# First attention of a two-layer decoder: splits in quarter pieces, two banks shared by turn and output in the last units, input loaded ahead of the mask

### What is the reference?

```python
def _L0_attn_ref(x, wq, wk, wv, wo):      # 16 heads of 128, 4 key/value heads, values of 32
    q = (x @ wq).reshape(B, S, N_HEAD, DQK)
    k = (x @ wk).reshape(B, S, N_KV_HEAD, DQK)
    v = (x @ wv).reshape(B, S, N_KV_HEAD, DV)
    ...
    q = apply_rope(q, cos, sin)
    k = apply_rope(k, cos, sin)
    ...
    scores = jnp.einsum('bhqd,bhkd->bhqk', q, k) / np.sqrt(DQK)
    scores = scores + mask[None, None, :, :]          # window of 128, and the first 64 keys
    attn = jax.nn.softmax(scores, axis=-1)
    out = jnp.einsum('bhqk,bhkd->bhqd', attn, v)
    ...
x = _layernorm(x + _L0_attn_ref(x, L0_attn_wq, L0_attn_wk, L0_attn_wv, L0_attn_wo), axis=-1)
x = _layernorm(x + _L0_xattn_ref(x, ctx_2048, mask_BxS2_bk0), axis=-1)
...
```

### What was edited?

The context's splits, which were one instruction for each piece, become four, one for each query tile of a unit, and the low halves go one unit later. The weights' high half is written behind query tile 1 and the low half behind tile 3, and the output weights go in four quarters over units 24 to 27. In the last units turn and output both take banks 0 and 1 in turn. At the start the last two parts of the input are loaded ahead of the mask, the fourth projection goes ahead of the second half of the value tiles, and the splits of the weights move forward. The next group's weights are loaded ahead of the context's pieces. The row of the cross attention's mask is made in two parts.

```diff
-    def split_lo(self, dve, i):
-        dve.wait_ge(self.ct_hi, i + 1)
-        self.c.nc.vector.scalar_tensor_tensor(out=self.part(self.low, i), in0=self.stage[i % 2][:], scalar=XS,
-                                              in1=self.part(self.high, i), op0=ALU.mult, op1=ALU.subtract).then_inc(self.ct_lo, 1)
+    def split_hi(self, act, i, k=None):
         act.wait_ge(self.piece_in[i % 2], 16 * (i // 2 + 1))
+        high, stage = self.part(self.high, i, k)
+        self.c.nc.scalar.activation(high, stage, ACT.Copy, scale=XS).then_inc(self.ct_hi, KD if k is None else 1)
+
+    def split_lo(self, dve, i, k=None):
+        dve.wait_ge(self.ct_hi, KD * (i + 1) if k is None else KD * i + k + 1)
+        high, _ = self.part(self.high, i, k)
+        low, stage = self.part(self.low, i, k)
+        self.c.nc.vector.scalar_tensor_tensor(out=low, in0=stage, scalar=XS, in1=high, op0=ALU.mult,
+                                              op1=ALU.subtract).then_inc(self.ct_lo, KD if k is None else 1)
...
         def z_turn_bank(t):
-            return 0 if t < QT else 2 + t % 2
+            return t % 2 if t < QT else 2 + t % 2
 
         def output_bank(t):
-            return 1 if t < QT else t % 2
+            return t % 2
...
-            for to, name in ((cos, "c_cos"), (sin, "c_sin"), (mask, "c_mask0")):
+            for to, name in ((cos, "c_cos"), (sin, "c_sin")):
                 sp.dma_start(to[:], c.inp[name]).then_inc(const_in, 16)
-            sp.dma_start(c.ident[:], c.inp["c_ident"]).then_inc(ident_in, 16)
             turned_input(2)
             turned_input(3)
+            sp.dma_start(mask[:], c.inp["c_mask0"]).then_inc(mask_in, 16)
+            sp.dma_start(c.ident[:], c.inp["c_ident"]).then_inc(ident_in, 16)
...
             for g in range(1, KVH):
+                load(g)
                 for i in (2 * g - 2, 2 * g - 1) if g < 3 else ():
                     after.load(sp, i)
-                load(g)
...
                 if t == QT:
                     pe.wait_ge(z_out, N)
                     pe.wait_ge(max_done, QT * N)
-                need(pe, zt_lo, t if t < QT else t - 1)
+                if t < QT:
+                    need(pe, added, t - 1)
+                else:
+                    pe.wait_ge(zt_lo, t - 1)
...
             def output(t):
+                if t == 0:
+                    pe.wait_ge(wo_lo, KD)
                 pe.wait_ge(zt_lo, t + 1)
-                need(pe, added, t if t < QT else t - 1)
+                need(pe, added, t - 1)
...
-            for n in range(3):
+            for n in range(4):
                 whole(n)
             for t in range(QT, NT):
                 value_tile(t)
-            whole(3)
...
-                if u in AHEAD:
-                    after.split_hi(act, AHEAD.index(u))
+                    if u in AHEAD:
+                        after.split_hi(act, AHEAD.index(u), qt)
...
             weights(0, 1)
-            dve.wait_ge(const_in, 48)
+            weights(0, 2)
+            dve.wait_ge(const_in, 32)
             cosines(0)
-            weights(0, 2)
+            weights(0, 3)
             cosines(1)
             turned_input(2)
             turned_input(3)
-            weights(0, 3)
             cosines(2)
+            weights(0, 4)
             for t in range(QT, NT):
                 value_part(t)
-            weights(0, 4)
+            dve.wait_ge(mask_in, 16)
...
-                for hh in {1: (0,), 2: (1,), 3: (2,), 4: (3,), 5: (4,)}.get(u % U, ()) if u < N - U else ():
-                    weights(u // U + 1, hh)
+                    if u < N - U and 0 < u % U <= REP + 1 and qt % 2:
+                        (weights_high if qt == 1 else weights_low)(u // U + 1, u % U - 1)
+                    if u - 1 in AHEAD:
+                        after.split_lo(dve, AHEAD.index(u - 1), qt)
+                    if N - U <= u < N - U + KD and qt % 2:
+                        (output_weights_high if qt == 1 else output_weights_low)(u - N + U)
...
-                if u in AHEAD:
-                    after.split_lo(dve, AHEAD.index(u))
-                if u == U:
-                    after.mask_row(dve)
-                if u == N - 4:
-                    output_weights()
+                if u - U in AHEAD[B:]:
+                    after.mask_row(dve, AHEAD.index(u - U) - B)
```

More of the change, by code:

```diff
@@ L2056, in load @@
         b, n = divmod(i, self.PIECES)
-        need(sp, self.ct_lo, i - 1)
+        need(sp, self.ct_lo, KD * (i - 1))
         src = self.c.inp["ctxT"][b][:, n * self.W:(n + 1) * self.W].rearrange("(k p) s -> p k s", p=P)
@@ L2062, in load_mask, with part, mask_row @@
         sp.dma_start(self.m32[:], self.c.inp["mask"].partition_broadcast(P)).then_inc(self.m_in, 16)
-    def part(self, parts, i):
+    def part(self, parts, i, k):
         b, n = divmod(i, self.PIECES)
-        return parts[b][:, :, n * self.W:(n + 1) * self.W]
-    def split_hi(self, act, i):
+        rows = slice(None) if k is None else slice(k, k + 1)
+        return parts[b][:, rows, n * self.W:(n + 1) * self.W], self.stage[i % 2][:, rows, :]
+    def split_hi(self, act, i, k=None):
         act.wait_ge(self.piece_in[i % 2], 16 * (i // 2 + 1))
-        self.c.nc.scalar.activation(self.part(self.high, i), self.stage[i % 2][:], ACT.Copy, scale=XS).then_inc(self.ct_hi, 1)
-    def split_lo(self, dve, i):
-        dve.wait_ge(self.ct_hi, i + 1)
-        self.c.nc.vector.scalar_tensor_tensor(out=self.part(self.low, i), in0=self.stage[i % 2][:], scalar=XS,
-                                              in1=self.part(self.high, i), op0=ALU.mult, op1=ALU.subtract).then_inc(self.ct_lo, 1)
-    def mask_row(self, dve):
+        high, stage = self.part(self.high, i, k)
[6 more added lines that the diff above has]
+                                              op1=ALU.subtract).then_inc(self.ct_lo, KD if k is None else 1)
+    def mask_row(self, dve, b):
         dve.wait_ge(self.m_in, 16)
-        self.c.nc.vector.tensor_scalar(self.mrow[:], self.m32[:].bitcast(U8)[0:1], 1.0, -NEG, ALU.subtract, ALU.mult).then_inc(self.m_done, 1)
-        self.c.nc.vector.memset(self.ones[:], 1.0).then_inc(self.m_done, 1)
+        self.c.nc.vector.tensor_scalar(self.mrow[:, b:b + 1, :], self.m32[:].bitcast(U8)[0:1, b:b + 1], 1.0, -NEG, ALU.subtract,
+                                       ALU.mult).then_inc(self.m_done, 1)
+        if b == 0:
+            self.c.nc.vector.memset(self.ones[:], 1.0).then_inc(self.m_done, 1)
 def phase_attn0(c, after, **end):
@@ L2172, in phase_attn0 @@
         zero = sb("zero", [P, D], F32)
-        wq_in, wk_in, wv_in, wo_in, const_in = sem("wq_in"), sem("wk_in"), sem("wv_in"), sem("wo_in"), sem("const_in")
+        wq_in, wk_in, wv_in, wo_in, const_in, mask_in = [sem(name) for name in ("wq_in", "wk_in", "wv_in", "wo_in", "const_in", "mask_in")]
         wv_hi, wv_lo, wo_hi, wo_lo = sem("wv_hi"), sem("wv_lo"), sem("wo_hi"), sem("wo_lo")
@@ L2259, in _ @@
             nc.gpsimd.memset(Vl[:, :, :, DV:VW], 0.0).then_inc(ones_done, 1)
-            pool.wait_ge(const_in, 48)
+            pool.wait_ge(const_in, 32)
             for u in range(-2, N):
@@ L2376, in _ @@
             values(N - 1)
-            pe.wait_ge(wo_lo, 1)
             for t in (QT, QT + 1):
@@ L2483, in _, with weights_high @@
         def _(dve):
-            def weights(g, hh):
+            def weights_high(g, hh):
                 if hh < 2:
@@ L2489, in weights, with weights_low @@
                 nc.vector.tensor_scalar(wh[:, g % 2, hh], src, WS, None, ALU.mult).then_inc(w_hi, 1)
+            def weights_low(g, hh):
+                src = wk32[:] if hh == 0 else wq32[:, :, (hh - 1) * DQK:hh * DQK]
                 dve.wait_ge(w_hi, (REP + 1) * g + hh + 1)
@@ L2523, in outputs, with output_weights_high, output_weights_low, weights @@
                                         rinv[:, u % 2, :].unsqueeze(2).broadcast_to([P, QT, DV]), ALU.mult).then_inc(z_out, 1)
[L2525 to L2529, removed]
+            def output_weights_high(k):
+                if k == 0:
+                    dve.wait_ge(wo_in, 16)
+                nc.vector.tensor_scalar(woh[:, k, :], wo32[:, k, :], WS, None, ALU.mult).then_inc(wo_hi, 1)
+            def output_weights_low(k):
+                dve.wait_ge(wo_hi, k + 1)
+                nc.vector.scalar_tensor_tensor(out=wol[:, k, :], in0=wo32[:, k, :], scalar=WS, in1=woh[:, k, :],
                                                op0=ALU.mult, op1=ALU.subtract).then_inc(wo_lo, 1)
+            def weights(g, hh):
+                weights_high(g, hh)
+                weights_low(g, hh)
             def z_part(t):
@@ L2682, in store_turned @@
             def store_turned(b):
-                sp.wait_ge(ct_lo, PIECES * (b + 1))
+                sp.wait_ge(ct_lo, KD * PIECES * (b + 1))
                 for n, part in enumerate((CTh, CTl)):
@@ L2724, in scores @@
                 b = t // QT
-                pe.wait_ge(ct_lo, PIECES * (b + 1))
```

(3 more changed lines are left out.)

### What does the profiler show before the change?

The page is one execution under the profiler, slowest core; times in us unless marked ns, Lnnn a source line. Parts: engine busy times, 40 slices in busy tenths (PEclk is TensorE's granted clock), DMA queues, the critical chain, the costliest instruction groups (busy, mean ns, idle before and its releaser), DMA issues. The chain is left out here.

```text
span 2081.4 us, 35510 instructions
## 1 busy us (share of the span) xinstructions
PE 1906.6 (92%) x12632; PEld 1173.5 (56%) x12632; DVE 1324.1 (64%) x2571; ACT 1080.8 (52%) x2127; POOL 640.1 (31%) x558
## 2 busy tenths in 40 slices
PE   7889879899999999989999999997888877999998
PEld 4556544478887788745445454453555542455553
DVE  6777666566566665667567485668899847454333
ACT  4777644343333433346456263563889973344333
POOL 4666501133334333221102010010666730222220
PEclk9999989999999999999999999996899868999999
DMA  6100016121110112114011100004500013666433
GB/s 215 47 26 2 1 47 212 52 68 51 50 47 29 46 41 71 47 53 113 21 41 42 40 20 0 1 1 96 116 2 3 3 42 137 197 181 173 122 67 96
DMA packets 107535, 136.31 MB, mean 65 GB/s; under 512 B 8408, under 2 KB 65880, under 8 KB 107376
## 3 DMA queue, kind: packets, MB, share of 16 engines
q1 hardware_dynamic: 100672, 118.66, 18.4%
q0 software_dynamic: 6720, 15.73, 3.9%
HBM read 108.28 MB, written 22.87 MB: 63 GB/s over the span
## 5 line engine op out<-in xcount | busy, mean ns | idle before, releaser
L1113 POOL TENSOR_TENSOR wl<-stage,wh 128x512 fp32r<-128x512 f32 x80 | 116.0, 1475 | 252.1 <-DVE wh L1108 252.1
L2944 POOL TENSOR_TENSOR PTl<-P,PTh 128x512 f16<-128x512 f32 (+2 forms) x160 | 148.6, 936 | 125.3 <-ACT PTh L3068 122.9
L1701 POOL TENSOR_TENSOR Zl<-z,Zh 128x512 f16<-128x512 f32 x32 | 51.2, 1600 | 415.9 <-ACT Zh L1861 415.9
L3067 ACT ACTIVATE P<-PS 128x512 f32<-128x512 f32 (+3 forms) x256 | 144.2, 563 | 46.4 <-PE PS L3012 43.4
L77 PE MATMUL PS<-XTh,wh 128*128 128x512 f16 x416 | 160.0, 385 | 4.7 <-PEq L130 2.8
L79 PE MATMUL PS<-XTh,wl 128*128 128x512 f16 x416 | 159.9, 384 | 0.0
L78 PE MATMUL PS<-XTl,wh 128*128 128x512 f16 x416 | 159.9, 384 | 0.0
L3068 ACT ACTIVATE PTh<-PS 128x512 f16<-128x512 f32 (+3 forms) x256 | 146.0, 570 | 0.0
L3084 DVE TENSOR_REDUCE M<-PS 128x1 f32<-128x640 f32 (+3 forms) x128 | 127.0, 1011 | 4.4 <-PE PS L2996 4.4
L1351 ACT ACTIVATE h<-PS,bup 128x512 f32<-128x512 f32 x64 | 44.0, 688 | 147.3 <-PE PS L79 146.5
L3012 PE MATMUL PS<-QS,KS 98*128 98x512 f16 (+3 forms) x256 | 101.3, 397 | 18.4 <-ACT PTh L3068 14.2
(11 more groups left out here) (377 smaller groups left out, 5854.1 us busy)
## 6 DMA issues: line engine op xcount, KB each, us to landing
stage<-in_ffn_W SPq DMA_DIRECT2D x18, 1024.0 KB, 5.3
stage<-in_ffn_Wg SPq DMA_DIRECT2D x9, 1024.0 KB, 5.4
stage<-in_ffn_Wup SPq DMA_DIRECT2D x16, 512.0 KB, 3.9
stage<-in_ffn_Wdn SPq DMA_DIRECT2D x16, 512.0 KB, 3.7
wq<-in_attn_wq SPq DMA_DIRECT2D x4, 1024.0 KB, 7.8
stage<-in_ctxT SPq DMA_DIRECT2D x8, 512.0 KB, 6.7
C<-in_ctx SPq DMA_DIRECT2D x8, 512.0 KB, 8.2
stage<-in_ffn_Wsw SPq DMA_DIRECT2D x16, 256.0 KB, 3.5
```

The source lines that it names most:

```text
L1113: self.c.nc.gpsimd.tensor_tensor(self.piece(self.low[q], ch), self.piece(self.stage, ch), plain(self.piece(self.high[q], ch)), ALU.subtrac ...
L2944: ops.tensor_tensor(PTl[:, (CT * n + kt) % RING, cols], P32[:, (CT * n + kt) % SLOTS, cols], PTh[:, (CT * n + kt) % RING, cols], ALU.subtr ...
L3067: nc.scalar.activation(P32[:, i % SLOTS, cols], c.PS[:, 4 + i % 2, cols], ACT.Exp, scale=SC)
```

### How fast was the old version?

| what | value |
|---|---|
| time, median of three runs | 2078.2 us (2075.65 to 2080.7) |
| time of the profiled execution | 2083.16 us |
| span of the profiled execution | 2081.4 us |
| TensorE busy over the span | 1906.6 us (92%) |
| VectorE, ScalarE, GpSimd busy over the span | 64%, 52%, 31% |
| TensorE busy, 40 to 78 us | 35.02 of 38 us |
| TensorE busy, 78 to 94 us (context split at units 6 and 7) | 13.21 of 16 us, granted clock 0.89 |
| TensorE busy, 132 to 146 us (context split at units 14 and 15) | 12.56 of 14 us |
| TensorE busy, 146 to 236 us | 85.13 of 90 us |
| TensorE busy, 236 to 246 us (output weights split) | 5.94 of 10 us, granted clock 0.92 |
| TensorE busy, 262 to 285 us | 16.27 of 23 us, granted clock 0.86 |

### What was predicted before the run?

TensorE was taken to set the pace in the first attention (first 300 us), idle only in short waits for VectorE. Gains summed to 17 us, less 3 us, left 14 us: 2064 us predicted, range 2057 to 2073 us.

### What happened to the run time?

Run time went down by 1.1%.

The changed kernel took 2055.36 us (median of four, 2050.33 to 2058.11), the kernel before 2079.45 us beside it: a ratio of 0.9888, with a 95% interval of 0.9872 to 0.9904. That is 23.3 us faster. The same kernel measured again gave 0.9899 (0.9885 to 0.9913), 21.0 us on the same base. The forecast was 2064 us, with 2057 us as its lower end.

The account below looks back on a forecast made before the run.

Parts of the forecast that it names:

- The discount of 3 us for waits that move on: Whole first attention: 3 us taken off the 17 us sum for waits that move on, leaving 14 us.
- The start: TensorE's 2.5 us wait for the input's low halves: input loaded ahead of mask, fourth projection fills the gap; 1.5 us gained.
- The feared late mask: Slower case: late mask and added instructions keep VectorE behind in every unit, ending at 2084 us; chance of slower 0.02.
- the whole splits were the waits of the transposes: Stretches splitting context and output weights: transposes wait 13.2 us on VectorE's whole splits; quarters gain 9 us.
- the banks' waits go almost whole: Last two units: second turn and second output product wait 3.4 and 3.6 us; two banks gain 5.5 of 7.0 us.
- a new wait of the third and fourth turn for the additions: Last two units: with two banks these turns wait for the additions, so 5.5 of 7.0 us is counted.
- The weights' splits: The weights' splits spread over the quarters: perhaps 1 us gained.

### Why was the prediction wrong?

The forecast was 14 us faster, as a sum of 17 us and a discount of 3 us; 23.3 us were measured, and 21.0 us when the same kernel was measured again. Both lie clear of 14 us. The direction and the places were right. The main cause of the faster time is that TensorE no longer waits while VectorE is held by whole splits, or by its own wait for ScalarE ahead of them. That gave 7.9 us for the context's splits, 2.4 us for the output weights', 1.8 us for the groups' weights' and 3.3 us at the start. Two banks in turn took away 6.4 us of waits in the last two units, and the mask's row gave 1.0 us back. That makes 20.8 us, found by undoing each part alone and reading where each unit begins. The forecast had 9, 1, 1.5, 5.5 and minus 3 us for the same things (the 9 us for context and output weights together), so every term was too cautious. The two that were furthest off are the failed steps.

- **The discount of 3 us for waits that move on is the first failed step.** It rested on no row. What was given back is 1.0 us for the mask's row; the 1.7 us that a quarter of the output weights costs beside GpSimd, and the new wait of 2.1 us at the start, are already in the parts above. The waits of the transposes fell from 13.2 to 5.0 us over the stretches that hold the splits and did not come back elsewhere, and the parts added up: the two banks brought 6.5 us to the kernel before and 6.4 us to the changed one.
- **The start was mis-sized, and in part for a wrong reason: this is the second failed step.** It was put at 1.5 us, as part of TensorE's wait of 2.5 us for the input, and laid to an earlier load and to a fourth projection that fills the gap. It brought 4.0 us at the first maximum, and 3.3 us when the units run. The loads put back alone left the first maximum at 28.47 us in one trace and 31.53 us in another; kernels with the new order of loads and of work ranged from 28.0 to 31.3 us, so nothing is seen of the loads. The order of work put back alone, VectorE's splits and the fourth projection together, brought the first maximum to 32.50 us. The distance from VectorE's split of the third input part to its first row maximum was 11.7 us in every trace with the old order and 7.7 us in nearly every one with the new. Which share is the projection's was not tried. What the forecast left out stands in the trace of the kernel before: beside the input, TensorE waited 1.9 us there for the low halves of the weights. In the traces at full clock that row is 3.1 us with the old order and gone with the new one, and all waits of TensorE up to unit 2 fell from 7.4 to 3.9 us. The feared late mask, which was to end at 2084 us, did not come: VectorE did not wait for it.
- **That the whole splits were the waits of the transposes** was right, and its size of 9 us a little small: undone, the context cost 7.9 us and the output weights 2.4 us. Whether the length of a block or the wait for the other engine counted was not asked. With whole splits whose low half comes one unit later only 2.3 us were lost, although the blocks were as long as before. So 5.6 of the 7.9 us go back to VectorE's wait for ScalarE's copy (2.33 us, ahead of a 2.10 us block), and quarters were worth 2.3 us.
- **That the banks' waits go almost whole** was right. Turn and output, which each owned one bank in the last two units, had 7.0 us of waits; 5.5 us were forecast, and with one bank each put back alone the marks lost 6.4 us. What was forecast as a new wait of the third and fourth turn for the additions did not show; only 0.9 us on a split stayed.
- **The weights' splits** were put at 1 us and brought 1.8 us, 0.6 us in each of three groups.

The sum of 20.8 us is near the second measurement and inside the interval of the first (20.0 to 26.6 us). Between the traces of the two kernels the last unit ends 22.6 us earlier. Of these, 2.8 us are that third input split, which began at 23.25 us in one trace and 20.42 us in the other; that start scattered from 20.4 to 23.8 us whatever the order. The units themselves gained 16.4 us, while the parts undone make 17.5 us: undone alone, a part can cost a little more than it did in the kernel before. Nothing was needed from the later stages. They took 1791.9 to 1802.6 us in the traces, and TensorE was busy for 1660.1 to 1670.0 us of that with the same number of instructions: the longer they took, the longer its own work took, and the granted clock was 0.96 or 0.95. What sets that from trace to trace is not shown.

### What carries over to other kernels?

Where a pacing engine is idle only in short waits, list them with the unit they stand in and ask for each what the releasing engine did just before. If it waited for a third engine there, try a lag of one unit first: here that brought 5.6 us, and cutting the work into quarters 2.3 us. Measure each part with the start of one instruction that recurs in every unit, which here told parts of 0.6 us apart, where four to six timed runs left 3 us or more to either side. At a start, list every wait of the pacing engine and not the one that the change is meant for, and do not take a share off a sum of waits unless a row says where they will come back. After moving a piece, look for the wait in which it had been hidden.

### What did the runs show of the hardware?

VectorE instructions took longer when they began while a GpSimd instruction was under way. With two inputs in SBUF it was 1.72 us instead of 0.68 us for a 128x512 split that began 0.10 us behind a GpSimd addition of 1.27 us, and 2.17 us instead of 1.22 us for a 128x1024 one of the kernel before:

```profile
83.76 2.17 DVE L2074 SCALAR_TENSOR_TENSOR CTl<-stage,CTh 128x1024 f16<-128x1024 f32 x1 [2.26 <-ACT CTh L2070]
...
83.58 1.27 POOL L2248 TENSOR_TENSOR r<-t,t 128x512 f32<-128x512 f32 x1
```

It began 0.18 us behind the addition and ended 1.08 us behind its end. The Trainium skill, in SBUF — State Buffer, section SBUF: two separate sides, says that a VectorE operation with two SBUF inputs and a GpSimd operation that reads SBUF exclude each other for a whole instruction, whichever starts first. The trace agrees: the rest of the addition plus the instruction's own shortest time is 1.85 and 2.31 us, against 1.72 and 2.17 us. An instruction with one input did it too: the half row of the mask took 0.67 us alone and 1.72 us when it began 0.09 us behind an addition of 1.27 us. A block of VectorE beside GpSimd is therefore longer than its work, and a quarter is not safe from it either: of the four output quarters one took 1.72 us, and moved two units earlier one of them did so again.

TensorE's granted clock fell in some stretches with long waits, and what it cost can be read. These rows are units 14 to 16 of the kernel before, of the kernel before with the two banks alone, which has the same code there, and of the changed kernel (stretch and its length, then TensorE, weight loads, VectorE, ScalarE and GpSimd busy, granted clock, DMA share, GB/s):

```profile
138.06:161.16 23.10, 19.11 (x196) 12.69 (x197) 16.32 (x46) 17.50 (x34) 14.21 (x12) 1.00 0.14 48
```

```profile
135.65:159.03 23.38, 20.67 (x196) 13.30 (x197) 16.37 (x47) 17.62 (x34) 14.21 (x12) 0.93 0.14 48
```

```profile
126.19:146.22 20.03, 19.26 (x198) 12.70 (x197) 16.46 (x52) 17.58 (x40) 14.64 (x12) 1.00 0.14 50
```

With the same splits and a granted clock of 0.93 instead of 1.00, TensorE was busy for 1.6 us more and the units took only 0.3 us longer, and its time without work fell from 4.0 to 2.7 us: the slower matmuls fill time in which it would have waited. So the pair's loss of 3.1 us against the changed kernel is the waits and not the clock. In the two units around the whole split of the output weights the clock counted for more: they took 14.69 us at 0.88 in the kernel before and 15.48 us at 0.78 with the two banks alone, against 11.02 us at 1.00 in the changed kernel:

```profile
235.25:249.94 14.69, 10.04 (x111) 7.26 (x109) 11.16 (x31) 10.15 (x22) 7.73 (x7) 0.88 0.01 2
```

```profile
233.08:248.56 15.48, 11.42 (x115) 8.73 (x114) 11.15 (x30) 10.19 (x22) 7.72 (x7) 0.78 0.01 2
```

```profile
222.47:233.49 11.02, 9.04 (x115) 7.09 (x116) 7.53 (x29) 10.15 (x22) 7.75 (x7) 1.00 0.01 2
```

The kernel with the output weights whole again ran there at 0.78 too and took 15.47 us, so up to 0.8 us of its loss of 2.4 us may not have been lost in the kernel before.
